# Twelve filler matmuls leave the final stage of a two-layer vision tower

## The chip, the cores and the metric

The kernel runs on all 8 NeuronCores of one Trainium2 chip. Each core takes 4 of the 32 images and computes them alone; nothing is exchanged between cores. The time is the device time of the slowest core in microseconds (us). In three runs the kernel before took 91.73 us as the median, 91.39 at the lowest and 94.08 at the highest.

## The reference, cut to what matters

32 images of 3x96x96 become 37 tokens each (36 patches and a class token) of width 256. Two layers follow, each with attention and a feed-forward part, each part ended by a residual sum and a layer norm. The change lies in the last of these parts, the quantised feed-forward block of the second layer:

```
def act_quant(x):
    scale = 127.0 / jnp.clip(jnp.max(jnp.abs(x), axis=-1, keepdims=True), EPS, None)
    q = jnp.clip(jnp.round(x * scale), -128.0, 127.0) / scale
g = bitlinear(x, w_gate)          # bitlinear: act_quant(x) @ weight_quant(w).T
u = bitlinear(x, w_up)
h = jnp.square(jax.nn.relu(g)) * u
return bitlinear(h, w_down)       # h is 1024 wide, the result 256
```

The row maximum in `act_quant` is taken over all 1024 hidden values of a token, so nothing of the down product can start before the whole hidden row of that token exists.

## The kernel before, in words

The 4 images of a core are worked as two pairs. The two images of a pair stand in one tile of 101 rows (37 tokens, a gap up to row 64, 37 tokens). Each engine has its own program written out by hand, and the engines meet through semaphores; an engine that waits at one instruction holds back all that stands behind it. PSUM banks are given out by a table, `FILLINGS`.

The last stage, for pair g:

- `gate_up(g, u)` (line 702), TensorE: one 512-wide block of the gate or the up product in bf16, two matmuls each. There are four blocks for each pair.
- ScalarE takes relu (L929) and square (L933) of a gate block. VectorE multiplies it with the up block (`hidden`, L1251), takes the largest absolute value over both halves (`hidden_size`, L1255) and works out the scale (`h_scale`, L1261 and L1263).
- `round_h`: the hidden row is scaled and rounded, in halves of 512. ScalarE does both halves of pair 0 and the second half of pair 1 (L939), VectorE the first half of pair 1 (L1268).
- `hidr_flip(g, u)` (line 712), TensorE: one half is turned over, four transposes of 101x128 in fp32 (L416, where all flips are recorded). `keep_hqt` copies it out as bf16, on ScalarE (L965) for three of the four halves and on VectorE (L1272) for the last.
- `down(g)` (line 720), TensorE: eight matmuls of 256 columns; the first four need the first turned half, the last four the second. VectorE then forms the residual sum (`norm3_sum`, L1279), and the last layer norm follows. Pair 0 ends on GpSimd, pair 1 on ScalarE and VectorE; one DMA for each pair writes the result.

`keep_warm(n, bank)` (line 420) issues n bf16 matmuls of 128x128 ones by 512 columns. They wait for nothing, and nothing reads what they write. Between the last gate and up block and `down(0)` there are three such places (lines 816, 818 and 820), with 8, 2 and 2 calls, all into bank 6. Other places of the kernel, among them the 72 small matmuls of `warm_up` at the start and the 9 calls ahead of the first gate block, issue fillers of the same kind. Every matmul of the kernel is recorded at L406, whatever its helper.

Of the kernel before, what the change touches and what calls it, by code (L numbers as in the profile page):

```python
# [92 lines left out]
def vit_tower(nc, consts, xw, qk0w, v0w, o0w, we, qk1w, v1w, o1w, wg, wu, wd, out):  # L93
    ctx = ExitStack()
    with ctx:
# [142 lines left out]
        banks = [psum[:, i, :] for i in range(8)]  # L238
# [165 lines left out]
        def _(pe):  # L404
            def mm(o, l, r, first=True, last=True):
                return nc.tensor.matmul(o, l, r, start=first, stop=last)  # L406
# [13 lines left out]
            def keep_warm(n, bank):  # L420

                for _ in range(n):
                    mm(bank[:, :].rearrange("p (r n) -> p r n", r=4), ones_b[:, :], ones_b[:, :].unsqueeze(1).to_broadcast([128, 4, 128]))
# [278 lines left out]
            def gate_up(g, u):  # L702
                ps = claim(pe, "gu", 4 * g + u)
                if u == 0:
                    pe.wait_ge(drained["xqt"], g + 1)
                    pe.wait_ge(wq_ready, 2)
                w = (gate_q, up_q)[u % 2]
                for k in range(KD):
                    last = mm(ps[0:GT, :], xqt[g][:, k, :], w[:, k, (u // 2) * 512:(u // 2) * 512 + 512], k == 0, k == KD - 1)
                last.then_inc(full["gu"], 1)  # L710

            def hidr_flip(g, u):
                ps = claim(pe, "hqt", 2 * g + u)
                if (g, u) == (1, 0):
                    pe.wait_ge(hidr_ready_v, 1)
                else:
                    pe.wait_ge(hidr_ready, min(2 * g + u + 1, 3))
                flip(ps, hidr[g][:, 512 * u:512 * u + 512], 4).then_inc(full["hqt"], 1)

            def down(g):  # L720
                ps = claim(pe, "down", g)
                pe.wait_ge(wq_ready, 3)
                for k in range(KF):
                    if k % 4 == 0:
                        pe.wait_ge(*drained_when("hqt", 2 * g + k // 4))
                    last = mm(ps[0:GT, 0:D], hqt[g][:, k, :], down_q[:, k, :], k == 0, k == KF - 1)
                last.then_inc(full["down"], 1)
# [85 lines left out]
                gate_up(0, u)  # L813
            for u in GU_ORDER[1]:
                gate_up(1, u)
            keep_warm(8, banks[6])
            hidr_flip(0, 0)
            keep_warm(2, banks[6])
            hidr_flip(0, 1)
            keep_warm(2, banks[6])  # L820
            down(0)
            hidr_flip(1, 0)
            hidr_flip(1, 1)
# [755 lines left out]
```

## Time and profile before

| | us |
|---|---|
| median of 3 runs (lowest, highest) | 91.73 (91.39, 94.08) |
| the profiled execution, whole | 91.65 |
| its span on the slowest core (core 6), first to last instruction | 89.5 |
| spans of the eight cores | 89.0 to 89.5 |
| TensorE busy / VectorE busy / ScalarE busy (core 6) | 74.0 / 49.8 / 47.6 |

The span leaves out 2.1 us of start and end around the instructions. The profiled execution is 0.08 us under the median. In the profile PE is TensorE's matmul, PEld its weight load, DVE VectorE, ACT ScalarE and POOL GpSimd. PEclk is the share of TensorE's full clock (2.4 GHz) that was granted: 1.00 is 2.4 GHz, 0.50 is 1.2 GHz. A busy PE counts fillers as work.

### The profile page before, as it was taken

What the parts mean: (1) busy time and instruction counts of PE and PEld (TensorE: products, weight loads), DVE (VectorE), ACT (ScalarE), POOL (GpSimd) and SP (SyncE); (2) the same over time, 40 slices, a digit from 0 to 9 for tenths busy, and PEclk for the clock granted to TensorE, in tenths of its full rate; (3) what the DMA queues carried; (4) which work ended last, traced back from release to release, by engine and by line L of the source; (5) the groups of instructions that cost most, each with busy time, mean ns of one, the idle gap of its engine ahead of it and who ended that gap; (6) DMA issues with size and microseconds to landing.
All of it is one profiled execution on the core that took longest, in us unless ns stands there. A gap on an engine that the chain in (4) does not pass through costs nothing.

```text
span 89.5 us, 2310 instructions; the slowest of 8 cores (89.0 to 89.5 us)
## 1 busy us (share of the span) xinstructions
PE 74.0 (83%) x932; PEld 57.4 (64%) x932; DVE 49.8 (56%) x138; ACT 47.6 (53%) x88; POOL 13.9 (15%) x41
## 2 busy tenths in 40 slices
PE   5968989976896969997999898999977969969500
PEld 5956878965765544564798897869966326447300
DVE  1340255885137678335171573886875874997740
ACT  6000010660376676389768578668930259997810
POOL 7940000000005000022000000000000258200360
PEclk9999999999999999999999999999999999999965
DMA  2889999999999999970000000000000000000003
GB/s 57 258 189 261 321 318 373 282 333 297 357 207 264 337 351 419 405 286 40 4 7 0 0 7 0 0 0 7 0 7 0 0 0 0 0 0 0 0 0 117
DMA packets 3689, 12.32 MB, mean 138 GB/s; under 512 B 352, under 2 KB 1504, under 8 KB 3040
## 3 DMA queue, kind: packets, MB, share of 16 engines
q1 hardware_dynamic: 3680, 12.19, 42.6%
q8 instruction: 7, 0.11, 0.5%
q14 instruction: 2, 0.02, 0.1%
HBM read 11.92 MB, written 0.26 MB: 136 GB/s over the span
## 4 chain that ended last, share of the span: by engine, by line
PE 53%; DVE 18%; DMA 9%; ACT 8%; issue 5%; SPq 3%; DVEq 0%
PE psum L406 46%; DMA cst<-in_consts 9%; PE psum L416 3%; PE psum L511 3%; SPq L381 2%; DVE p L1072 2%; DVE nmax L1070 2%; DVE hmax L1255 1%; DVE stats L1098 1%; SPq L384 1%; ACT v1w_hi L829 1%; DVE k_of L1059 1%; ACT space_xw L829 1%; DVE o L1094 1%; ACT space_qk L939 1%
## 5 line engine op out<-in xcount | busy, mean ns | idle before, releaser
L1430 POOL TENSOR_TENSOR rstd<-var_eps,mhalf 101x1 f32<-101x1 f32 x6 | 3.3, 554 | 64.1 <-DVE var_eps L1108 42.6
L406 PE MATMUL psum<-ones_b 128*128 128x512 bf16 x35 | 9.0, 379 | 0.0
L406 PE MATMUL psum<-h2t,space_qk 128*128 128x148 f32 x64 | 8.5, 288 | 0.0
L406 PEld LDWEIGHTS psum<-h2t,space_qk 128*128 128x128 f32 x64 | 8.2, 188 | 0.1
L925 ACT ACTIVATE ff_raw<-ff_raw,magic_t,winv 128x1024 f32<-128x1024 f32 x6 | 7.3, 1238 | 0.4 <-DVE winv L1305 0.4
L406 PE MATMUL psum<-space_xw 64*37 64x37 f32 (+1 forms) x152 | 5.6, 216 | 1.6 <-DMA space_xw<-in_xw 1.1
L406 PEld LDWEIGHTS psum<-space_xw 64*37 64x37 f32 (+1 forms) x152 | 4.6, 124 | 2.8 <-DMA space_xw<-in_xw 1.6
L919 ACT ACTIVATE wq<-ff_raw 128x1024 bf16<-128x1024 f32 x6 | 6.3, 1053 | 0.0
L1070 DVE TENSOR_REDUCE nmax<-psum 101x16 f32<-101x592 f32 x4 | 3.1, 771 | 5.7 <-PE psum L406 5.7
L829 ACT ACTIVATE q<-psum 128x296 f32<-128x296 f32 x1 | 0.4, 417 | 10.9 <-PE psum L406 10.9
L844 ACT ACTIVATE p<-p 101x592 f32<-101x592 f32 x4 | 2.8, 712 | 4.7 <-DVE p L1072 4.7
L406 PEld LDWEIGHTS psum<-ones_b 128*128 128x128 bf16 x35 | 3.3, 100 | 2.8 <-issue 0.4
L406 PE MATMUL psum<-o1t,space_vo 128*128 128x148 f32 x32 | 4.5, 293 | 0.6 <-DVE o1t L1148 0.6
L406 PE MATMUL psum<-we_raw,xs 128*32 128x256 f32 x64 | 4.1, 383 | 0.8 <-issue 0.8
L406 PEld LDWEIGHTS psum<-o1t,space_vo 128*128 128x128 f32 x32 | 4.1, 188 | 0.7 <-DVE o1t L1148 0.7
L406 PE MATMUL psum<-ones_b,few_ones 128*32 128x64 bf16 x72 | 3.5, 227 | 1.1 <-DVE ones_b L1322 1.1
L406 PE MATMUL psum<-wq,xqt 128*101 128x512 bf16 x16 | 3.8, 380 | 0.5 <-issue 0.5
L511 PE MATMUL psum<-cst,p 101*101 101x101 f32 x32 | 3.8, 261 | 0.5 <-ACT p L844 0.5
L1317 DVE TENSOR_SCALAR wq<-ff_raw 128x2048 bf16<-128x2048 f32 x3 | 3.7, 1217 | 0.8 <-ACT ff_raw L925 0.8
L406 PEld LDWEIGHTS psum<-ones_b,few_ones 128*32 128x32 bf16 x72 | 3.4, 121 | 1.1 <-DVE ones_b L1322 1.1
L829 ACT ACTIVATE space_xw<-psum 128x296 f32<-128x296 f32 x8 | 3.3, 413 | 1.3 <-PE psum L406 1.1
L949 ACT ACTIVATE lack<-psum,mv 101x256 f32<-101x256 f32 x2 | 0.9, 474 | 5.5 <-DVE mv L1227 5.5
(187 smaller groups left out, 166.0 us busy)
## 6 DMA issues: line engine op xcount, KB each, us to landing
we_raw<-in_we SPq DMA_DIRECT2D x4, 512.0 KB, 12.9
space_qk<-in_qk1w SPq DMA_DIRECT2D x2, 1024.0 KB, 23.0
space_vo<-in_v1w SPq DMA_DIRECT2D x1, 1024.0 KB, 10.3
ff_raw<-in_wg SPq DMA_DIRECT2D x1, 1024.0 KB, 17.4
ff_raw<-in_wu SPq DMA_DIRECT2D x1, 1024.0 KB, 23.3
ff_raw<-in_wd SPq DMA_DIRECT2D x1, 1024.0 KB, 25.1
space_vo<-in_o1w SPq DMA_DIRECT2D x1, 1024.0 KB, 25.8
space_w<-in_qk0w SPq DMA_DIRECT2D x2, 256.0 KB, 7.9
```

The lines of the kernel that those rows point to most:

```text
L381: sp.dma_start(space_xw[:, c], blocks(xw, 128 * c.start, c.stop - c.start)).then_inc(w_in[f"xw{i}"], 16)
L406: return nc.tensor.matmul(o, l, r, start=first, stop=last)
L416: last = nc.tensor.transpose(ps[0:size, i * step:i * step + GT], src[:, i * size:(i + 1) * size], (ident if id_ is None else id_)[0:GT, 0:GT])
L511: last = nc.tensor.transpose(banks[BANKS_OF[kind, b][m // 4]][0:GT, m % 4 * GT:(m % 4 + 1) * GT], pairs_of[:, m, 0:GT], ident[0:GT, 0:GT])
L829: return nc.scalar.activation(o, i, ACT.Copy, scale=scale)
L844: nc.scalar.activation(p[b][:, :, 0:S], p[b][:, :, 0:S], ACT.Exp).then_inc(p_exp[layer], 1)
L919: nc.scalar.activation(wq[:, i, c], ff_raw[i][:, c], ACT.Abs, accum_out=wabs[:, 2 * i + half:2 * i + half + 1]).then_inc(wabs_ready, 1)
L925: nc.scalar.activation(x, x, ACT.Identity, scale=winv[:, i:i + 1], bias=magic_t[:, :]).then_inc(wround, 1)
L1070: nc.vector.tensor_reduce(nmax[b][:, :, :], half_banks(f"s{layer}", b), AX.X, ALU.max, negate=True).then_inc(nmax_ready[layer], 1)
L1072: nc.vector.tensor_tensor(score_rows(b), half_banks(f"s{layer}", b), nmax[b][:, :, :].unsqueeze(3).to_broadcast([GT, 2, 8, S]), ALU.add).t ...
L1317: nc.vector.tensor_scalar(wq[:, i, :], ff_raw[i][:, :], ROUND, 1.0, ALU.subtract, ALU.min).then_inc(wclip, 1)
L1430: nc.gpsimd.tensor_tensor(rstd[g][:, i:i + 1], var_eps[g][:, i:i + 1], mhalf[0:GT, :], ALU.pow).then_inc(ln_rstd, 1)
```

## The change

The three `keep_warm` calls of the last stage are taken out. Nothing is put in their place, and no other line changes.

```
             for u in GU_ORDER[1]:
                 gate_up(1, u)
-            keep_warm(8, banks[6])
             hidr_flip(0, 0)
-            keep_warm(2, banks[6])
             hidr_flip(0, 1)
-            keep_warm(2, banks[6])
             down(0)
             hidr_flip(1, 0)
             hidr_flip(1, 1)
```

## Rows read from the trace of the kernel before

**Rows 1.** The chain that ended last, core 6: start us, us, what it was.

```profile
76.08 0.70 DVE space_qk L1251
...
76.80 1.23 DVE hmax L1255
...
78.50 0.82 ACT space_qk L939
79.33 0.14 issue
79.46 0.54 PE psum L416 x4
80.00 0.43 PE psum L406 x2
80.43 0.35 PE psum L416 x4
80.78 1.33 PE psum L406 x10
82.11 0.48 PE psum L416 x4
```

**Rows 2.** Timeline, core 6, TensorE: start us, us, operation, count [idle before <-releaser].

```profile
74.08 2.75 PE L406 MATMUL psum<-wq,xqt 128*101 128x512 bf16 x12
76.68 1.89 PE L406 MATMUL psum<-ones_b 128*128 128x512 bf16 x8
79.46 0.54 PE L416 MATMUL psum<-cst,space_qk 101*128 101x101 f32 x4 [0.89 <-ACT space_qk L939]
80.62 0.60 PE L406 MATMUL psum<-ones_b 128*128 128x512 bf16 x2
81.05 1.06 PE L406 MATMUL psum<-wq,hqt 128*101 128x256 bf16 x8
82.04 0.89 PE L416 MATMUL psum<-cst,space_vo 101*128 101x101 f32 x8
83.36 1.05 PE L406 MATMUL psum<-wq,hqt 128*101 128x256 bf16 x8 [0.43 <-ACT hqt L965]
```

**Rows 3.** Timeline, core 6, ScalarE and VectorE, the same columns.

```profile
78.50 1.52 ACT L939 ACTIVATE space_qk<-space_qk,magic_t,hscale 101x512 f32<-101x512 f32 x2
...
80.03 0.60 ACT L965 ACTIVATE hqt<-psum,nmagic_t 128x404 bf16<-128x404 f32 x1
81.40 0.49 DVE L1268 TENSOR_SCALAR space_vo<-space_vo,hscale 101x512 f32<-101x512 f32 x1
82.61 0.60 ACT L965 ACTIVATE hqt<-psum,nmagic_t 128x404 bf16<-128x404 f32 x1 [0.40 <-PE psum L416]
82.96 0.58 DVE L1272 TENSOR_SCALAR hqt<-psum 128x404 bf16<-128x404 f32 x1 [0.33 <-PE psum L416]
```

**Rows 4.** Stages, core 6: us, busy (x count) of PE, PEld, DVE, ACT, POOL, PEclk, DMA.

```profile
76.90:79.40 2.50, 1.67 (x8) 0.58 (x6) 2.43 (x5) 2.38 (x5) 0.19 (x1) 1.00 0.00 0
82.00:84.40 2.40, 1.97 (x17) 1.55 (x16) 1.58 (x4) 1.98 (x3) 0.15 (x1) 1.00 0.00 0
84.40:85.70 1.30, 0.01 (x1) 0.00 (x0) 1.09 (x3) 0.32 (x2) 1.11 (x3) 1.00 0.00 0
85.70:89.50 3.80, 0.00 (x0) 0.00 (x0) 0.58 (x2) 0.29 (x1) 0.80 (x1) 0.50 0.20 69
```

**Rows 5.** Stages, core 1, after its last matmul.

```profile
84.20:88.70 4.50, 0.03 (x1) 0.00 (x0) 1.67 (x5) 0.63 (x3) 1.92 (x3) 1.00 0.17 58
88.70:89.30 0.60, 0.00 (x0) 0.00 (x0) 0.00 (x0) 0.00 (x0) 0.00 (x0) 0.52 0.00 0
```

**Rows 6.** Timeline, core 2, TensorE, first microseconds (longest idle of any core).

```profile
7.44 0.77 PE L406 MATMUL psum<-space_xw 128*128 128x148 f32 x4 [1.44 <-DMA space_xw<-in_xw]
```

**Rows 7.** Groups by shape, core 1, TensorE, 5.6 to 6.5: count | busy us, mean ns.

```profile
L406 PE MATMUL psum<-space_xw 128*128 128x148 f32 x6 | 1.8, 481 | 0.0
```

**Rows 8.** The same groups, core 1, 7.1 to 8.0.

```profile
L406 PE MATMUL psum<-space_xw 128*128 128x148 f32 x9 | 1.3, 289 | 0.0
```

**Rows 9.** Stage, core 1, 5.3 to 6.7, columns as in rows 4.

```profile
5.30:6.70 1.40, 1.40 (x7) 1.40 (x8) 0.00 (x0) 0.00 (x0) 0.14 (x1) 1.00 0.87 189
```

**Rows 10.** Groups by shape, core 6, TensorE, 79.4 to 84.6, columns as in rows 7.

```profile
L406 PE MATMUL psum<-wq,hqt 128*101 128x256 bf16 x16 | 2.1, 274 | 0.4 <-ACT hqt L965 0.4
...
L416 PE MATMUL psum<-cst,space_vo 101*128 101x101 f32 x8 | 0.9, 254 | 0.0
```

**Rows 11.** Timeline, the first matmuls of cores 1 and 3, in this order.

```profile
1.09 4.02 PE L406 MATMUL psum<-ones_b,few_ones 128*32 128x64 bf16 x72 [1.09 <-DVE ones_b L1322]
5.04 3.13 PE L406 MATMUL psum<-space_xw 128*128 128x148 f32 x16
...
1.08 3.46 PE L406 MATMUL psum<-ones_b,few_ones 128*32 128x64 bf16 x72 [1.08 <-DVE ones_b L1322]
```

More of the change, by code:

```diff
@@ L815, in _ @@
                 gate_up(1, u)
-            keep_warm(8, banks[6])
             hidr_flip(0, 0)
-            keep_warm(2, banks[6])
             hidr_flip(0, 1)
-            keep_warm(2, banks[6])
             down(0)
```

## The prediction

> **What bounds the kernel now.** I read the chain of waits first, to see whether the twelve calls lie on it. In the last stage it runs through VectorE (product, row maximum, scale), ScalarE's rounding and then TensorE [rows 1]. TensorE idles 0.89 us before the first flips, which wait for ScalarE's rounded half [rows 2]. So the first eight fillers, done at 78.57, end before anything is ready to follow them. The two pairs of two are drawn into the chain only because TensorE works in order: the chain counts 0.43 us for one pair, and the other is inside the x10 group [rows 1]. Whether they delay anything is asked below.
>
> Next I read the timelines of the three engines and marked what each TensorE group waits for [rows 2, 3]. Then I read the granted clock by stages, because filler matmuls have no reader: the only things they can touch are TensorE's order, its clock and PSUM. In core 6 the last matmul ends at 83.36 + 1.05 = 84.41, and the clock goes from 1.00 to 0.50 (2.4 to 1.2 GHz) at 85.70, 1.3 us later [rows 2, 4]. In core 1 the matmuls are over at 84.23 (0.03 us of the stage that begins at 84.20) and the clock stays at 1.00 for 4.5 us more, to about 88.70 [rows 5]. Up to there it is never below 1.00.
>
> **The change, part by part.**
>
> *The eight calls.* They cost nothing now and give nothing back: 76.68 + 1.89 = 78.57, against the flips' start at 79.46. Their cover is the VectorE chain of pair 0. What stands in their place is idle time. Gate and up work ends at 74.08 + 2.75 = 76.83, so TensorE is idle for 2.63 us.
>
> *The two pairs.* The first group of flips ends at 80.00, and ScalarE's second half is rounded at 78.50 + 1.52 = 80.02; the second flips start, by the chain, at about 80.27 and can start near 80.15. `down(0)` starts at 81.05 and could start once the first `hqt` copy is done: 80.03 + 0.60 = 80.63, plus 0.15 (the step from 83.21 to 83.36 for the other pair) = 80.78. It gains 0.27 us [rows 2, 3]. But the next work on TensorE, the flips of pair 1, needs VectorE's rounding, done at 81.40 + 0.49 = 81.89, and starts at 82.04, the same 0.15 behind it. That step does not move. The gain at the end is 0; I bound it at 0 to 0.1 us.
>
> *The clock.* This is the disputed term. The trace does not show a gap of 2.63 us in the middle of work. Its nearest rows are these. The longest idle time that a core went through at a kept clock is 1.44 us [rows 6]. After the last matmul, core 6 lost its clock after 1.3 us, with 1.97 us of TensorE work in the 2.4 us ahead of that; core 1 kept its own for 4.5 us [rows 4, 5]. So the delay differs from core to core, and the gap of 2.63 us lies inside its spread. It is followed by flips with pauses between them, not by dense work. With eight cores and the slowest one counted, I take it that most cores lose the clock between 76.83 + 1.3 = 78.1 and 76.83 + 4.5 = 81.3 us.
>
> What does a low clock cost? The start of the kernel shows it. Core 1's embedding matmuls take 481 ns each between 5.6 and 6.5 us and 289 ns from 7.1 us on, and fill 1.8 us with 6 calls against 1.3 us with 9 [rows 7, 8]. That is 0.30 us against 0.144 us for a call, a factor of 2.1. The clock column says 1.00 there too [rows 9]; for these first microseconds I believe the durations and not the column. I take it that spacing doubles at 1.2 GHz, and that the last call of a group takes longer by its own extra spacing and some 0.03 us.
>
> Terms, from [rows 2]: `down` runs at (1.05 - 0.27) / 7 = 0.11 us a matmul, where 0.27 is the length of one [rows 10], so at the low clock 0.22. Flips, 0.25 long, run at (0.89 - 0.25) / 7 = 0.09, so at the low clock 0.18. Four flips end 3 x 0.09 + 0.12 = 0.39 us later, a whole `down` 7 x 0.11 + 0.14 = 0.91 us later.
>
> *Sum, the likeliest case.* A core loses the clock about when the first flips run and has it back for `down(1)`. `down(0)` starts at 80.78, and eight matmuls at 0.22 keep TensorE until 82.54. The flips of pair 1 start there and not at 82.04: +0.50. The slack of 0.27 us is used up in this. The four flips that ScalarE's copy waits for cost +0.39. `down(1)` then runs at the full clock. Together +0.89 us on the execution of 91.65, so 92.5; against the median of 91.73 that is 92.6. VectorE's copy of the last half ends later too (eight low-clock flips), but `down(1)` needs it only four matmuls after its start, which has 83.80 - 83.54 = 0.26 us to spare now; I leave up to 0.15 us for it.
>
> That the clock comes back within the stage I take from the start of the kernel. TensorE's first call is at 1.09 in both cores, yet the 72 small calls take 4.02 us in core 1 and 3.46 us in core 3, which had the full clock for part of them; core 1 still has low durations at 6.5 us [rows 7, 11]. So about 2.7 to 5.7 us of steady calls went by before a rise. From 79.46 that gives 82.2 to 85.2, and for a core whose clock fell late, later still.
>
> **A rule that speaks otherwise.** The measured fall 1.3 us after the last call in core 6 makes me expect a fall here. The Trainium skill, TensorE: Matmul & The Clock Gate, section Why this matters for your kernels, advises to avoid long idle gaps between bursts, and the gap here is shorter than the one it warns of; by that rule the clock would stay and the sum would be 91.7. That is the second rival, and core 1's 4.5 us are the row that would agree with it.
>
> **The rivals.**
>
> *Low to the end (slower by over 2%).* The clock falls before 79.46 and doesn't return while anything is left: the flips and `down` groups, with pauses for the copies, would not be enough to bring it back. Then the first flips end 0.39 later, `down(0)` starts at 80.00 + 0.39 + 0.03 + 0.60 + 0.15 = 81.17 and keeps TensorE to 82.93 (+0.89 against 82.04), four flips add 0.39 and `down(1)` 0.91: +2.19, or 93.8. A core that falls later, or gets the clock back during `down(1)`, comes to +1.1 to +2.0. The point of decision is whether the clock is back by about 84.5, where `down(1)` starts. For it: core 1's rise took more than 5 us of steady calls. Against it: core 3's took under 3.5, and from 79.46 on slow matmuls leave few pauses. Price 93.0 to 93.8; it is over 2% only above 93.6.
>
> *Nothing happens.* No core, or no core that counts, loses the clock, and VectorE's chain sets the end as now: 91.6 to 91.8. For it: core 1's 4.5 us and the 1.44 us idle that was survived [rows 5, 6]. Against it: eight cores with different delays would all have to be on the lucky side.
>
> *A gain.* If the fillers did delay the chain, the most that could come back is what the chain gives to one pair, 0.43 us, so 91.3. VectorE's rounding at 81.89 excludes nearly all of it.
>
> **How the numbers follow.** Clock lost and regained in time: 0.45, at 92.2 to 92.9, the likeliest, 92.6. Clock low into `down(1)` or to the end: 0.34, at 93.0 to 93.8, of which about 0.15 above 93.56. No effect: 0.17, at 91.6 to 91.8. A gain of a few tenths: 0.04. A measurement of this kernel can tell a change from none from about 2% on, that is outside 89.9 to 93.56; so slower 0.15, faster 0.02, within 0.83. The range 91.6 to 93.5 takes in the case of no effect and leaves out the top of the first rival and the gain.
>
> **What would show it.** The clock column should read below 1.00 somewhere between 78 and 85 us in most cores, and the flips and `down` matmuls there should take about 0.38 and 0.40 us each in place of 0.25 and 0.27. The flips of pair 1 should start near 82.5, not 82.04. The idle time before the first flips should read about 2.6 us and their start stay at 79.46; if it moves, the step on VectorE's chain is wrong. If the clock reads 1.00 throughout and the time is 91.7, the clock step is wrong. If `down(1)` also has 0.40 us matmuls, the first rival holds.

## The result

The changed kernel takes 92.66 us as the median of 6 runs (92.39 to 93.78), the kernel before 91.67 in 6 runs beside them. The ratio is 1.0116, 95% interval 1.0078 to 1.0154: slower by 1.2%, clear of noise and inside 2%. The forecast was 92.6 us, range 91.6 to 93.5. (Ratios are made from the runs in which no other disturbance slowed a die; the profiled execution, 92.83 us, is one of those, and medians are over all runs.)

The granted clock of each core of the changed kernel comes first. The rows below are those of cores 0, 1, 2 and 5, from 77.0 to 84.8 us, where all cores of the kernel before read 1.00; columns as in [rows 4].

```profile
77.00:84.80 7.80, 5.55 (x32) 4.49 (x32) 5.67 (x14) 6.27 (x10) 0.49 (x3) 0.78 0.00 0
77.00:84.80 7.80, 4.59 (x28) 3.90 (x28) 6.09 (x13) 6.08 (x11) 0.38 (x2) 0.78 0.00 0
77.00:84.80 7.80, 5.59 (x28) 4.93 (x29) 5.51 (x12) 5.80 (x9) 0.38 (x2) 0.61 0.00 0
...
77.00:84.80 7.80, 4.26 (x32) 3.08 (x32) 6.58 (x15) 6.65 (x10) 1.18 (x4) 1.00 0.00 0
...
```

Cores 0, 1, 3, 4, 6 and 7 read 0.78, core 2 reads 0.61 and core 5 reads 1.00. So seven of eight cores spent part of the last stage at 1.2 GHz. In the next three fences are the TensorE timelines of core 1, core 2 (the slowest) and core 5, with the columns of [rows 2].

```profile
79.72 0.55 PE L416 MATMUL psum<-cst,space_qk 101*128 101x101 f32 x4 [2.62 <-ACT space_qk L936]
80.42 0.91 PE L416 MATMUL psum<-cst,space_qk 101*128 101x101 f32 x4 [0.16 <-ACT space_qk L936]
81.12 1.99 PE L406 MATMUL psum<-wq,hqt 128*101 128x256 bf16 x8
82.91 1.16 PE L416 MATMUL psum<-cst,space_vo 101*128 101x101 f32 x8
84.50 1.05 PE L406 MATMUL psum<-wq,hqt 128*101 128x256 bf16 x8 [0.43 <-ACT hqt L962]
```

```profile
79.03 1.61 PE L416 MATMUL psum<-cst,space_qk 101*128 101x101 f32 x8 [2.62 <-ACT space_qk L936]
80.72 1.92 PE L406 MATMUL psum<-wq,hqt 128*101 128x256 bf16 x8
82.43 1.55 PE L416 MATMUL psum<-cst,space_vo 101*128 101x101 f32 x8
84.09 1.77 PE L406 MATMUL psum<-wq,hqt 128*101 128x256 bf16 x8
```

```profile
79.11 0.54 PE L416 MATMUL psum<-cst,space_qk 101*128 101x101 f32 x4 [2.62 <-ACT space_qk L936]
...
83.01 1.05 PE L406 MATMUL psum<-wq,hqt 128*101 128x256 bf16 x8 [0.43 <-ACT hqt L962]
```

Take the **tail**, from the start of the first flips to the end of the last matmul. It is 84.41 - 79.46 = 4.95 us in the kernel before [rows 2] and 4.94 to 4.95 on each of its cores. In the changed kernel core 5, which kept its clock, needs 83.01 + 1.05 - 79.11 = 4.95 too. Core 1 needs 5.83 (+0.88) and core 2 needs 6.83 (+1.88). The other five (cores 0, 3, 4, 6 and 7) lie between 5.76 and 5.96. The stages of core 2 and of core 1 say when the clock was low:

```profile
76.40:78.70 2.30, 0.01 (x1) 0.00 (x0) 2.23 (x5) 2.17 (x5) 0.19 (x1) 1.00 0.00 0
78.80:85.50 6.70, 6.29 (x31) 5.61 (x32) 4.11 (x9) 4.78 (x8) 0.38 (x2) 0.50 0.00 0
85.70:88.90 3.20, 0.16 (x2) 0.00 (x0) 1.67 (x5) 0.29 (x1) 1.75 (x2) 1.00 0.12 41
```

```profile
79.70:80.10 0.40, 0.38 (x4) 0.36 (x4) 0.37 (x2) 0.40 (x1) 0.00 (x0) 1.00 0.00 0
80.20:83.50 3.30, 3.14 (x17) 2.82 (x17) 2.20 (x5) 1.98 (x4) 0.19 (x1) 0.50 0.00 0
83.60:86.90 3.30, 1.52 (x14) 1.10 (x12) 2.22 (x7) 2.13 (x4) 1.31 (x3) 1.00 0.00 0
```

Core 2 lost the clock in the idle time and had it back only near the end of `down(1)`. Core 1 lost it at about 80.1, while its first flips ran, and had it back at about 83.5, within the flips of pair 1. Both kinds and the third, no loss at all, stand side by side in one execution of one program. The chip's time is that of whichever core ends last.

### The profile page after: what moved, and what is told of

The parts are those of the page before. It is cut to its first block, busy times and chain, and to the rows that moved or that the text cites. A ratio compares the mean times of both kernels' runs of the same rounds, so it can differ in the third digit from the quotient of the medians.

```text
span 90.7 us, 2286 instructions; the slowest of 8 cores (88.9 to 90.7 us)
## 1 busy us (share of the span) xinstructions
PE 75.3 (83%) x920; PEld 60.2 (66%) x920; DVE 48.9 (54%) x138; ACT 47.5 (52%) x88; POOL 13.9 (15%) x41
## 4 chain that ended last, share of the span: by engine, by line
PE 59%; DVE 16%; DMA 8%; ACT 7%; issue 5%; SPq 1%; DVEq 0%; ACTq 0%
PE psum L406 51%; DMA space_xw<-in_xw 8%; PE psum L416 5%; PE psum L511 3%; DVE p L1069 2%; DVE nmax L1067 2%; DVE hmax L1252 1%; DVE stats L1095 1%; SPq L381 1%; ACT v1w_hi L826 1%; ACT space_xw L826 1%; DVE o L1091 1%; ACT space_qk L936 1%; DVE stats L1219 1%; ACT p L841 1%
## 5 line engine op out<-in xcount | busy, mean ns | idle before, releaser
L406 PE MATMUL psum<-space_xw 64*37 64x37 f32 (+1 forms) x152 | 6.1, 223 | 0.7 <-ACT space_xw L826 0.5
L406 PEld LDWEIGHTS psum<-space_xw 64*37 64x37 f32 (+1 forms) x152 | 5.5, 132 | 1.6 <-ACT space_xw L826 1.1
L406 PE MATMUL psum<-ones_b 128*128 128x512 bf16 x23 | 5.9, 379 | 0.0
L406 PE MATMUL psum<-ones_b,few_ones 128*32 128x64 bf16 x72 | 4.0, 242 | 1.1 <-DVE ones_b L1319 1.1
L406 PEld LDWEIGHTS psum<-ones_b,few_ones 128*32 128x32 bf16 x72 | 3.9, 130 | 1.1 <-DVE ones_b L1319 1.1
L416 PE MATMUL psum<-cst,space_qk 101*128 101x101 f32 x10 | 2.0, 361 | 3.0 <-ACT space_qk L936 2.6
L416 PEld LDWEIGHTS psum<-cst,space_qk 101*128 101x128 f32 x10 | 1.5, 201 | 4.0 <-issue 3.1
```

Of the source, the lines that this page charges most:

```text
L416: last = nc.tensor.transpose(ps[0:size, i * step:i * step + GT], src[:, i * size:(i + 1) * size], (ident if id_ is None else id_)[0:GT, 0:GT])
```

## The experiments

The theory was that the twelve calls have one effect, to keep TensorE's clock at 2.4 GHz through a stage in which it has little to do. The rivals were order (the pairs keep TensorE's queue moving), program pace, and a loss that does not depend on the idle time.

### Which of the calls count

The eight alone: lines 818 and 820 of the kernel before are left out, line 816 stays.

```
             keep_warm(8, banks[6])
             hidr_flip(0, 0)
-            keep_warm(2, banks[6])
             hidr_flip(0, 1)
-            keep_warm(2, banks[6])
             down(0)
```

> The eight calls are back, the two pairs stay out. Clock theory (the loss comes from the granted clock, which falls because TensorE is idle for 2.6 us before the first flips): the idle time is again 0.9 us, no core reads below 1.00 before its last matmul, first flips to last matmul take 4.9 to 5.0 us on every core as in the kernel before (79.46 to 84.41), and the time is 91.7 us, ratio to the kernel before 1.00. Order theory (the pairs keep TensorE's queue moving between flips, so their loss counts too): half of the loss stays, 92.1 to 92.4 us, with the clock at 1.00. If the short pauses alone are enough to lose the clock, some cores dip late and the time is 92.2 to 92.7.

Measured: 91.71 us, ratio 0.9994 (0.9956 to 1.0032). No core is low in the last stage, and the tail is 4.94 or 4.95 on all eight. TensorE, core 1:

```profile
76.82 1.89 PE L406 MATMUL psum<-ones_b 128*128 128x512 bf16 x8
79.61 0.54 PE L416 MATMUL psum<-cst,space_qk 101*128 101x101 f32 x4 [0.90 <-ACT space_qk L937]
80.32 0.54 PE L416 MATMUL psum<-cst,space_qk 101*128 101x101 f32 x4 [0.17 <-ACT space_qk L937]
80.93 1.26 PE L406 MATMUL psum<-wq,hqt 128*101 128x256 bf16 x8
82.19 0.89 PE L416 MATMUL psum<-cst,space_vo 101*128 101x101 f32 x8
83.50 1.05 PE L406 MATMUL psum<-wq,hqt 128*101 128x256 bf16 x8 [0.43 <-ACT hqt L963]
```

`down(0)` now starts 1.32 us after the first flips in place of 81.05 - 79.46 = 1.59, that is 0.27 us earlier, and pair 1's flips start 2.58 us after them in both kernels [rows 2]. So the two pairs delay `down(0)` by 0.27 us, and nothing at the end depends on it. Order as the cause is out: with the eight calls in place the pairs are not needed.

The two pairs alone:

```
-            keep_warm(8, banks[6])
             hidr_flip(0, 0)
             keep_warm(2, banks[6])
             hidr_flip(0, 1)
             keep_warm(2, banks[6])
```

> The two pairs are back, the eight calls stay out. Clock theory: the 2.6 us of idle time stays, so most cores still dip to 0.50; four fillers of 0.22 us at the full clock and 0.43 at the low one now stand between slow flips and slow down matmuls and lie on the path. The time is that of the changed kernel or a little worse, 92.6 to 93.2 us. Order theory: half of the loss is back, 92.1 to 92.4. If the pairs are what holds the clock, 91.7.

Measured: 93.41 us, ratio 1.0187 (1.0133 to 1.0242), above what I expected. That this is worse than with none of the calls (1.0116, up to 1.0154) is likely and not shown, since the intervals overlap. In the profiled execution only cores 0 and 1 lost the clock; the other six kept it, with a tail of 4.94 to 4.95. But the two that lost it have a tail of 6.47. Core 1:

```profile
79.54 0.54 PE L416 MATMUL psum<-cst,space_qk 101*128 101x101 f32 x4 [2.62 <-ACT space_qk L938]
79.91 0.97 PE L406 MATMUL psum<-ones_b 128*128 128x512 bf16 x2
...
81.35 1.06 PE L406 MATMUL psum<-ones_b 128*128 128x512 bf16 x2
82.20 1.63 PE L406 MATMUL psum<-wq,hqt 128*101 128x256 bf16 x8
...
84.96 1.05 PE L406 MATMUL psum<-wq,hqt 128*101 128x256 bf16 x8 [0.43 <-ACT hqt L964]
```

At 1.2 GHz the fillers themselves are slow, 0.97 and 1.06 us for two in place of 0.60, and they stand between the real groups: `down(0)` starts 2.66 us after the first flips. That the pairs hold the clock in more cores is seen in one profile and is no statistic. It would not help anyway, since one low core is enough for the slowest to pay, and a low core pays more here: 6.47 us against the 5.76 to 5.96 of the changed kernel's cores with one low stretch.

### Is it array work, and how much of it

No-operations in place of the calls:

```
+            def hold(n):
+                for _ in range(n):
+                    pe.nop(nofuse=True)
...
-            keep_warm(8, banks[6])
+            hold(38)
             hidr_flip(0, 0)
-            keep_warm(2, banks[6])
+            hold(8)
             hidr_flip(0, 1)
-            keep_warm(2, banks[6])
+            hold(8)
```

> In place of the fillers stand no-operations of TensorE's sequencer, 38, 8 and 8, which hold its program but use no array. Clock theory: they do nothing for the clock, so 92.4 to 92.9 us as for the changed kernel, with dips to 0.50 in most cores. Order theory (what matters is that TensorE's program is busy or paced there): 91.7 us.

Measured: 93.17 us in 4 runs, ratio 1.0155 (1.0102 to 1.0208), somewhat above the range expected for the clock theory; the highest of the four, 93.83, is the profiled one. Its slowest core, core 4, kept the clock in the last stage (tail 4.95) but had lost it from 30.15 us on, of which more below. Five other cores lost it in the last stage. Core 3:

```profile
79.45 1.61 PE L416 MATMUL psum<-cst,space_qk 101*128 101x101 f32 x8 [2.62 <-ACT space_qk L943]
81.14 1.92 PE L406 MATMUL psum<-wq,hqt 128*101 128x256 bf16 x8
```

So 54 no-operations do not hold the clock, and the calls that did hold it gave the array work. How long the no-operations took is not shown: the trace has no rows for them, and `down(0)` starts 1.32 us after the first flips in the cores that kept the clock (78.34 and 79.66 in core 0), as it does without any. The rival that it is enough to occupy TensorE's program is therefore tested only weakly here.

Small calls in place of the large ones, 59, 13 and 13 of them:

```
+            def keep_warm_small(n, bank):
+                for _ in range(n):
+                    mm(bank[0:32, 0:WARM_COLUMNS], few_ones[:, :], ones_b[:, 0:WARM_COLUMNS])
...
-            keep_warm(8, banks[6])
+            keep_warm_small(59, banks[6])
...
```

> In place of the fillers stand small ones as in the first stage (128x32 weights, 64 columns), 59, 13 and 13, some 1.9, 0.4 and 0.4 us of them. If any steady matmul work holds the clock: no dips, 91.7 us. If only wide ones do: dips in most cores, 92.4 to 92.9 us.

Measured: 92.02 us, ratio 1.0033 (1.0010 to 1.0055). All eight cores read 1.00 and have a tail of 5.18 or 5.19. Core 1:

```profile
77.13 1.89 PE L406 MATMUL psum<-ones_b,few_ones 128*32 128x64 bf16 x59
79.82 0.54 PE L416 MATMUL psum<-cst,space_qk 101*128 101x101 f32 x4 [0.80 <-ACT space_qk L943]
80.29 0.55 PE L406 MATMUL psum<-ones_b,few_ones 128*32 128x64 bf16 x13
80.77 0.57 PE L416 MATMUL psum<-cst,space_qk 101*128 101x101 f32 x4
81.27 0.55 PE L406 MATMUL psum<-ones_b,few_ones 128*32 128x64 bf16 x13
81.75 1.08 PE L406 MATMUL psum<-wq,hqt 128*101 128x256 bf16 x8
...
83.95 1.05 PE L406 MATMUL psum<-wq,hqt 128*101 128x256 bf16 x8 [0.43 <-ACT hqt L969]
```

Narrow and short calls, many of them for about the same time, held the clock as well as wide ones. I had expected 91.7, and the 0.24 us by which the tail is longer are order: `down(0)` starts 1.93 us after the first flips, and this delay is larger than the 0.27 us that are free.

Four calls in place of the eight, without the pairs:

```
-            keep_warm(8, banks[6])
+            keep_warm(4, banks[6])
```

> Four calls in place of the eight, no pairs. The idle time before the first flips is then about 1.75 us, between the 0.9 us at which all eight cores kept the clock and the 2.6 us at which most lost it. Clock theory: the chance of a dip falls with the idle time; some cores dip, most do not, and since the slowest core counts the time lies between, 91.8 to 92.5 us. If a dip needs nearly the whole gap, 91.7; if 1.75 us is as bad as 2.6 us, 92.7.

Measured: 92.86 us, ratio 1.0089 (1.0018 to 1.0159), on the chip on which the changed kernel took 92.81. Core 5 of this kernel:

```profile
77.19 1.03 PE L406 MATMUL psum<-ones_b 128*128 128x512 bf16 x4
79.97 0.54 PE L416 MATMUL psum<-cst,space_qk 101*128 101x101 f32 x4 [1.76 <-ACT space_qk L937]
80.67 0.54 PE L416 MATMUL psum<-cst,space_qk 101*128 101x101 f32 x4 [0.17 <-ACT space_qk L937]
81.29 1.89 PE L406 MATMUL psum<-wq,hqt 128*101 128x256 bf16 x8
```

Seven cores of eight lost the clock, all of them after the first flips had begun. The expected middle way did not come: an idle time of 1.76 us is about as bad as one of 2.62, and only 0.9 us was harmless. The falls come 0.8 to 2.2 us after the gap has ended. That what follows the gap counts too, short flips with waits between them, is argued from this and from the six cores that kept the clock across 2.62 us with the two pairs behind it; it is not shown.

### The changed kernel again

> The changed kernel once more, for a second trace of all eight cores. Theory: most cores dip, those that have the clock back for the second down block need 5.7 to 6.0 us from first flip to last matmul, those still low in it 6.5 to 6.9, and a core without a dip 4.95; the time is 92.4 to 92.9 us. Which kind sets the end depends on when each core's clock falls, not on the work.

Measured: 92.81 us, ratio 1.0138 (1.0098 to 1.0178). In the profiled execution cores 0 and 6 kept the clock (tail 4.94), cores 1 to 5 had it low for one stretch (5.76 to 5.96), and core 7 for a longer one (6.89). Over the two traces that makes three cores without loss, eleven with one stretch and two with a long one. The tails came as expected. The profiled execution itself took 96.4 us, as core 7 had also lost its clock in a wait of 2.31 us for input data at the start:

```profile
11.59 1.36 PE L406 MATMUL psum<-space_xw 128*128 128x148 f32 x4 [2.31 <-DMA space_xw<-in_xw]
```

### Another gap of the same kernel

The twelve calls are back, the nine ahead of the first gate block are out:

```
-WARM_FFN = 9
+WARM_FFN = 0
```

> The twelve calls are back; instead the nine ahead of the first gate block are left out, which leaves TensorE idle for about 1.9 us between 69.9 and 71.8 us. If the clock theory carries over to another gap: some cores dip there and then run up to 16 matmuls of 512 columns at up to twice their spacing of 0.216 us, and the time rises by 0.5 to 3 us, 92.2 to 94.7. If the length of 1.9 us is harmless because dense work surrounds it: no dips, 91.7 us.

Measured: 93.24 us, ratio 1.0108 (1.0067 to 1.0149). All eight cores lost the clock there, after an idle time of 2.42 us, where 1.9 had been expected. Four of the ten runs took 95.1 to 95.9 us, above the expected range; they have no trace. Core 3, first its timeline and then the low stage:

```profile
72.35 0.57 PE L416 MATMUL psum<-cst,space_qk 101*128 101x101 f32 x2 [2.42 <-DVE space_qk L1241]
73.43 1.92 PE L406 MATMUL psum<-wq,xqt 128*101 128x512 bf16 x4 [0.51 <-issue]
...
75.48 4.15 PE L406 MATMUL psum<-wq,xqt 128*101 128x512 bf16 x12
```

```profile
71.50:78.20 6.70, 5.34 (x15) 2.93 (x16) 3.47 (x13) 3.70 (x7) 3.78 (x16) 0.50 0.00 0
```

The four first gate and up matmuls take 1.92 us in place of 1.04, the other twelve 4.15 in place of 2.75 [rows 2]. The 1.04 us is from the kernel before, core 6:

```profile
72.74 1.04 PE L406 MATMUL psum<-wq,xqt 128*101 128x512 bf16 x4 [0.51 <-issue]
```

Those are 2.3 us more on this core, yet by the ratio the chip's time rose by 1.1% (by 1.3 us in the median): in the kernel before, the flips of the last stage wait 0.89 us behind the eight calls [rows 2]. Here they start right behind the last of them, at 81.32, so that wait has taken up part of the delay.

### A third thin place, in the kernel before

In the profile of the kernel with the eight calls alone, core 0 has a span of 91.9 us and the other cores 88.4 to 89.7. Its stages:

```profile
26.00:30.00 4.00, 3.20 (x22) 2.15 (x22) 2.80 (x19) 2.90 (x8) 1.12 (x2) 1.00 1.03 300
30.10:36.80 6.70, 5.93 (x50) 3.37 (x48) 4.43 (x11) 2.06 (x4) 0.00 (x0) 0.50 0.98 355
```

Just ahead of the fall lies the routing stage: eight matmuls of 8 columns, then 0.7 us of waiting for h1. The other cores have the same work and the same wait and kept the clock. Core 0:

```profile
26.79 1.09 PE L406 MATMUL psum<-wr_even,y0t 128*101 128x8 f32 x8
28.57 0.65 PE L406 MATMUL psum<-h,cst 101*101 101x256 f32 x2 [0.69 <-ACT h L862]
```

The edit adds three calls there to the kernel with the eight calls alone.

```
             route(1)
+            keep_warm(3, banks[6])
             residual_moe(0)
```

> The eight calls are back, the two pairs stay out, and three calls are added where TensorE waits 0.7 us for h1 at about 28 us. In the profile of the kernel with the eight calls alone, core 0 read 0.50 from 30.05 to 36.87 us and was 2.3 us behind the others. Theory that it is the same mechanism at another thin place (16 columns of routing work, waits around it): the added calls stop dips there; the profile shows 1.00 on all cores up to the last matmul and the usual time is 91.7 to 91.9 us (the calls may end 0.1 us after h1). Rival, that the dip at 30 us has another cause (current, transfers): it is seen about as often as before, in some executions, 93 to 94 us.

Measured: 91.92 us, ratio 1.0016 (0.9985 to 1.0048). Of its 10 runs one lies above 92.5 us (100.03). Of the 31 runs of the kernel before on that chip, 12 lie at 92.78 or above. Core 3, where the calls stand:

```profile
27.76 0.81 PE L406 MATMUL psum<-ones_b 128*128 128x512 bf16 x3
28.60 0.65 PE L406 MATMUL psum<-h,cst 101*101 101x256 f32 x2
```

Two calls in their place:

```
+            keep_warm(2, banks[6])
```

> The eight calls alone, and two added calls (0.43 us) in the 0.7 us at about 28 us in place of three. If the added calls are what stops the dips at 30 us: no profile and no usual run with them, as with three calls, and since two calls end before h1 is there, 91.7 us, ratio to the kernel before 1.000 (three gave 1.0016). If two do not fill enough, dips at 30 us are seen again in about one execution of three, as in the kernel before. If the kernel before without them is as good, the ratio is 1.000 and the spread of the runs is the same.

Measured: 92.16 us, ratio 1.0008 (0.9964 to 1.0053); 3 of 12 runs at 92.86 or above.

> The kernel with three added calls once more, beside the one with two, for its spread: if the calls stop the dips at 30 us, hardly any run lies between 92.7 and 94 us, where about a third of the runs of the kernel before lie; if they do not, about a third does.

Measured beside it: 92.03 us, ratio 1.0012 (0.9974 to 1.0050); no run of 12 above 92.49. On that chip 14 of the 23 runs of the kernel before lie at 93.67 or above, and their median over all runs is 93.77. With three calls, 21 of 22 runs on two chips are at 92.49 or below. The median over all runs is 1.7 us below that of the kernel before on the second chip and level on the first (91.92 against 91.94), and by the ratio the two kernels are level on both. Two calls leave the matter open: 3 of 12 is fewer than 14 of 23, and it may be chance.

In all 14 runs of the kernel before at 93.67 us or above, the core with the longest span has a mean granted clock of 0.94 to 0.97, and in the nine others, at 92.55 or below, no core is under 0.978. So the late core is one whose clock was low for a while. Where in the kernel that was is known only for the traces. That the three added calls prevent it is not shown either: the kernel with the eight calls alone was not run on these two chips, and on a third it had 2 of 11 runs at 93.5 us or above, where the kernel before had 7 of 19 at 92.8 or above.

## Why the prediction was right, and where it was not

- *The eight calls hide nothing but idle time; the flips' start does not move.* Right, when counted from the end of the gate and up blocks: TensorE idles 2.62 us before the flips (2.63 forecast), and the tail of a core that kept its clock is unchanged. By the clock of the execution the start differs from core to core, 78.11 to 79.72 us.
- *The two pairs: `down(0)` 0.27 us earlier, nothing at the end.* Right, 0.27 measured with the eight calls alone.
- *When the clock falls: 78.1 to 81.3 us.* Right for all seven cores (core 2 between 78.70 and 78.80, the latest at 81.2); in the second trace core 5 fell at 82.0 and core 7, whose flips start over 3 us later than those of the others, at 82.9. But the reading behind the range does not hold. It took the 1.3 and 4.5 us as delays that a core counts from its last matmul. In the trace's record of the clock the moment goes with the start of the kernel: in six of the seven cores the fall comes 75.1 us after that core's clock first rose (core 6: 3.9 and 79.0 us; core 3: 6.1 and 81.2), in core 2 it comes 71.7 us after (7.1 and 78.75). In the kernel before it comes 81.9 us after on all eight cores (core 6: 3.8 and 85.7; core 1: 6.8 and 88.7), which gives the 1.3 and the 4.5 us. That the range fitted was luck in this part.
- *When the clock comes back: 82.2 to 85.2 us, for a late fall later still.* Right for six cores (82.4 to 84.6), and missed for core 2: it fell first, at 78.75, and rose last, at 85.6.
- *What the low clock costs.* Flips of 0.38 us and `down` matmuls of about 0.40 were forecast. In core 2 the groups by shape read:

```profile
L406 PE MATMUL psum<-wq,hqt 128*101 128x256 bf16 x16 | 3.7, 408 | 0.2
L416 PE MATMUL psum<-cst,space_qk 101*128 101x101 f32 x8 | 1.6, 382 | 2.6 <-ACT space_qk L936 2.6
```

- *The sum for a core that has the clock back for `down(1)`: +0.89.* Core 1 shows +0.88 and the others with one low stretch +0.8 to +1.0; in cores 3, 4 and 7 the clock came back only within `down(1)` (at 84.6, 83.6 and 84.1), a case that the first rival priced at +1.1 or more. The two terms were off in opposite directions. Pair 1's flips start 82.91 - 79.72 = 3.19 us after the first ones, +0.61 in place of +0.50, since the second flip group was low already. From there to `down(1)` it is 1.59 us, +0.27 in place of +0.39, since the clock came back within those flips.
- *Which core sets the end.* This step missed. The likeliest case let the slowest core have its clock back for `down(1)`. In the profiled execution the slowest was core 2, which fell before the first flips and was low until about 85.6: the first rival's mechanism, with +1.88 on the tail against the +1.1 to +2.0 that stood there for a core that gets it back during `down(1)`. That the time was still only 92.83 us is luck of that core: its first flips started at 79.03, 0.43 us before those of core 6 in the kernel before, and from its last matmul to its end it took 90.7 - 85.86 = 4.8 us in place of 89.5 - 84.41 = 5.1. The smaller loss carries nearly the same number by itself, though: core 1, the likeliest case as forecast, has a span of 90.3 us, and core 3, with +0.87 on the tail, 90.5, against 90.7 for core 2. I gave the two cases separate chances for the chip as a whole. They are kinds of cores, and both traced executions of the changed kernel hold both. The price of an execution is the largest sum of a core's arrival and its loss.
- *No effect*, the rival that the Trainium skill's advice on idle gaps stood for (TensorE: Matmul & The Clock Gate, section Why this matters for your kernels), held for one core of eight in one trace and two in the other. The gap of 2.62 us was not harmless, nor was one of 1.76 us (seven cores of eight low), so by that rule, as the prediction read it, one would have expected 91.7 us, and the measurement decides against it. *A gain* did not appear: 0.9994 without the pairs.

## What to carry to other kernels

A filler matmul that nothing reads is to be judged by the real matmuls behind it, not by its own time on the path: take the rows at both clocks, double the spacing of what follows the gap (eight `down` matmuls took 1.92 us in core 2 and 1.06 us in the kernel before), and keep in mind that one low core of eight sets the end. Fill most of the idle time ahead of thin work (0.9 us left over was harmless here, 1.76 was not) and not the places between its pieces, where a filler is itself slow once the clock is low; check that the last filler ends before the wait does. If a kernel's runs scatter by some microseconds, look early at the granted clock of the one core that is late.

## What was not expected of the hardware

- The same program, in one execution, lost the clock on seven cores and kept it on one, at moments spread over 2.5 us (78.75 to 81.2), and those moments go with the moment at which each core's clock had first risen, more than 70 us earlier.
- An execution that was 2.3 us slower than its kernel's median (94.03 against 91.71) had one core whose clock fell at 30 us, just after a stage of 8-column matmuls (0.50 from 30.1 to 36.8 us), while the other seven were on time. With three fillers there, one of 22 runs took over 92.49 us. That the slower runs of the kernel before had their low stretch at this place is argued from two traces (30.05 and 30.15 us) of other variants, and that the fillers removed it is not shown.
- Fillers four times narrower in weights and eight times shorter in columns, 59 in place of 8, hold the clock; 54 no-operations do not.
